# A decoder layer with a new order of its stages, ten matmuls on ones at the beginning, and finer waits around the first weight tile

## The edit

Four things are changed.

- Both layers follow a table. The one of layer 1 has the same 547 stages in another order, some of them close to their old places. Layer 2, which had a rule of slots, gets a table of its own. In the old rule slot 0 ran C.0, sign.1.0, rope.1.0, sign.1.1, B.1.1, rope.1.1, sign.1.2, D.0, B.1.2, rope.1.2, scale.0, A.2, ..., E.0; in the new table all of sign.1 stands behind E.0.
- VectorE writes ones into `yl`, and TensorE runs ten matmuls on them (128x128 by 128x512, f16) into bank Z ahead of the gate's matmuls. Their result is not read.
- The waits are finer. The gate's weights have a semaphore of their own, so that ScalarE waits for xT alone; the projection's three kinds of matmuls run one kind after the other within a half, and wait for `xl` and for `w_low` only where the kind begins that reads them.
- VectorE makes the low part of the first weight tile, GpSimd begins with the second.

The order of the loads changes too: the constants `pack16` before the last part of the first weights, W_z of group 0 before the later parts of group 1, and the first `w_kc_q` before W_z of group 3. A stage `busy` is defined in both layers; neither table has it.

```diff
--- before.py
+++ after.py
@@ -219,59 +219,73 @@
 
 LAYER_1 = """
-gate.0.0 gate.0.1 gate.0.2 conv.0.0.1 conv.0.0.2 conv.0.0.3 tap.0.0 split.2 conv.0.1.1 split.3 conv.0.1.2 pj.0.0.0
-tap.0.1 conv.0.1.3 conv.0.2.1 conv.0.2.2 pj.0.0.1 pj.0.1.0 pj.0.1.1 conv.0.2.3 gate.0.3 gate.0.4 conv.0.3.1 tap.0.2
-conv.0.3.2 split.4 pj.0.2.0 split.5 conv.0.3.3 conv.0.4.1 tap.0.3 pj.0.2.1 conv.0.4.2 pj.0.3.0 silu.0.0 pj.0.3.1
-conv.0.4.3 pj.0.4.0 pj.0.4.1 split.6 tap.0.4 silu.0.1 split.7 pj.0.5.0 tap.0.5 conv.0.5.1 conv.0.5.2 conv.0.5.3
-conv.0.6.1 split.8 split.9 tap.0.6 silu.0.2 pj.0.5.1 tap.0.7 conv.0.6.2 conv.0.6.3 pre.0 conv.0.7.1 pj.0.6.0
...
+gate.0.0 gate.0.1 tap.0.0 gate.0.2 conv.0.0.1 pj.0.0.0 conv.0.0.2 split.2 conv.0.0.3 pj.0.0.1 pj.0.1.0
+gate.0.3 gate.0.4 pj.0.1.1 tap.0.1 split.3 split.4 pj.0.2.0 conv.0.1.1 conv.0.1.2 pj.0.2.1 split.5 conv.0.1.3 conv.0.2.1
+pj.0.3.0 conv.0.2.2 conv.0.2.3 tap.0.2 pj.0.3.1 conv.0.3.1 conv.0.3.2 pj.0.4.0 tap.0.3 pj.0.4.1 conv.0.3.3
+conv.0.4.1 pre.0 silu.0.0 conv.0.4.2 conv.0.4.3 conv.0.5.1 tap.0.4 pj.0.5.0 split.6 conv.0.5.2 conv.0.5.3 split.7
+conv.0.6.1 conv.0.6.2 conv.0.6.3 tap.0.5 pj.0.5.1 conv.0.7.1 pj.0.6.0 split.8 conv.0.7.2 silu.0.1
+pj.0.6.1 split.9 tap.0.6 pj.0.7.0 silu.0.2 pj.0.7.1 conv.0.7.3 tap.0.7 kv.0 silu_q.0 conv.1.0.1 knorm.0 squares.0
...
+LAYER_2 = """
+A.0 rope.0.0 sign.0.0 B.0.0 rope.0.1 rope.0.2 split_q.2 sign.0.1 B.0.1 sign.0.2 B.0.2 A.1 C.0 rope.1.0 split_k.2
+B.1.0 D.0 rope.1.1 B.1.1 scale.0 A.2 B.1.2 split_q.3 E.0 rope.1.2 sign.1.0 split_o.0 B.2.0 F.0 rope.2.0 split_q.4 C.1
+sign.1.1 B.2.1 D.1 scale.1 sign.1.2 sign.2.0 rope.2.1 B.2.2 A.3 E.1 rope.2.2 sign.2.1 rope.3.0 G.0 split_o.1 B.3.0
+rope.3.1 split_k.4 B.3.1 C.2 sign.2.2 F.1 rope.3.2 sign.3.0 split_q.5 split_o.2 D.2 scale.2 B.3.2 A.4 rope.4.0
+split_q.6 G.1 E.2 C.3 split_k.6 B.4.0 F.2 B.4.1 sign.3.1 B.4.2 sign.3.2 sign.4.0 D.3 rope.4.1 rope.4.2 A.5 sign.4.1
+G.2 B.5.0 E.3 scale.3 split_o.3 B.5.1 C.4 sign.4.2 rope.5.0 F.3 sign.5.0 B.5.2 D.4 rope.5.1 rope.5.2 A.6 G.3
+split_o.4 sign.5.1 B.6.0 split_o.5 E.4 sign.5.2 sign.6.0 scale.4 C.5 rope.6.0 sign.6.1 F.4 split_q.7 D.5 B.6.1
...
+def stages(table):
+
+    for word in table.split():
         name, *numbers = word.split(".")
         yield (name, *map(int, numbers))
...
@@ -393,10 +408,14 @@
             kind, g, c = tiles[n]
             eng.wait_ge({"z": s_pz, "pj": s_pp}[kind], (8 if kind == "pj" else HG) * g + c + 1)
 
+        def low_made(eng, n):
+
+            eng.wait_ge(*((g_wl, n) if n else (d_wl, 1)))
+
         def tile_split(eng, n):
 
             eng.wait_ge(a_wh, n + 1)
-            eng.wait_ge(g_wl, n + 1)
+            low_made(eng, n)
 
         def wait(eng, sem, n):
             if n > 0:
@@ -409,6 +428,8 @@
                     l, dst, n = ((l_wk, 0, KG), (l_wv, KG, HG), (l_wq, KG + HG, KG))[part]
                     if g >= 2:
                         tile_split(sp, place["pj", g - 2, dst + n - 1])
+                        if g == 2 and part == 0:
+                            tile_split(sp, 0)
                     sp.dma_start(wp[g % 2][:, dst:dst + n], a["W_qkv"][g, :, dst:dst + n]).then_inc(l[g % 2], 16)
 
                 def load_z(g):
@@ -422,20 +443,24 @@
                     sp.dma_start(wo, a["W_out"][g]).then_inc(l_wo, 16)
 
                 sp.dma_start(xT, a["xT"]).then_inc(l_xT, 16)
-                sp.dma_start(wba, a["W_ba"]).then_inc(l_xT, 16)
+                sp.dma_start(wba, a["W_ba"]).then_inc(l_wba, 16)
                 load_qkv(0, 0)
                 sp.dma_start(e.packs["pack32"], a["pack32"]).then_inc(l_32, 16)
                 load_qkv(0, 1)
+                sp.dma_start(e.packs["pack16"], a["pack16"]).then_inc(l_16, 16)
                 load_qkv(0, 2)
-                sp.dma_start(e.packs["pack16"], a["pack16"]).then_inc(l_16, 16)
-                for part in range(3):
-                    load_qkv(1, part)
+                load_qkv(1, 0)
                 load_z(0)
+                load_qkv(1, 1)
+                load_qkv(1, 2)
                 sp.dma_start(xacc, a["x"]).then_inc(l_x, 16)
                 load_o(0)
-                for g in range(2, GRP):
-                    for part in range(3):
-                        load_qkv(g, part)
+                load_qkv(2, 0)
+                load_qkv(2, 1)
+                load_qkv(2, 2)
+                load_qkv(3, 0)
+                load_qkv(3, 1)
+                load_qkv(3, 2)
                 load_z(1)
                 load_o(1)
                 sp.dma_start(e.ctx_rows[:, 0], a["ctx"]).then_inc(l_ctx, 16)
@@ -444,10 +469,10 @@
                 sp.dma_start(e.wkv, a["w_kc_kv"]).then_inc(l_ctx, 16)
                 sp.dma_start(e.wkr, a["W_kr"]).then_inc(l_ctx, 16)
                 load_z(2)
+                sp.dma_start(e.wkq, a["w_kc_q"][0]).then_inc(e.first_wkq, 16)
                 load_z(3)
                 tile_split(sp, place["pj", GRP - 1, 7])
                 sp.dma_start(e.wq_in, a["WqT"][0]).then_inc(e.first_wq, 16)
-                sp.dma_start(e.wkq, a["w_kc_q"][0]).then_inc(e.first_wkq, 16)
                 load_o(2)
@@ -463,15 +488,24 @@
             def _(pe):
                 FA, FB, FC, X, Y, Z = B[:6]
 
+                def stay_busy(n):
+
+                    for _ in range(n):
+                        pe.matmul(Z, yl[:, 0, 0, :], yl[:, 0].rearrange("p h t -> p (h t)"), start=True, stop=True)
+
                 def gate_(n):
 
                     if n == 0:
-                        pe.wait_ge(l_xT, 32)
+                        pe.wait_ge(d_busy, 1)
+                        stay_busy(10)
+                        pe.wait_ge(l_xT, 16)
+                        pe.wait_ge(l_wba, 16)
                         for t in range(NT):
                             for k in range(DC):
                                 ins = pe.matmul(B[0][:, t * 32:(t + 1) * 32], xT[:, k, t * P:(t + 1) * P], wba[:, k, :],
                                                 start=(k == 0), stop=(k == DC - 1))
                         ins.then_inc(p_ba, 1)
+                        stay_busy(0)
                     if n == 3:
                         pe.wait_ge(d_pre, 9)
                         pe.wait_ge(l_32, 16)
@@ -514,15 +548,16 @@
                                         start=True, stop=True)
                     ins.then_inc(p_kr, 1)
 
-                def split_parts(n):
-
-                    tile_split(pe, n)
+                def project(bank, tile, ks):
+                    n = place[tile]
                     high, low = (w[n % RING].rearrange("p (k m) -> p k m", k=DC) for w in (wh, wl))
-                    return (high, xh), (high, xl), (low, xh)
-
-                def project(bank, tile, ks):
-                    for k in ks:
-                        for part, (w, x) in enumerate(split_parts(place[tile])):
+                    pe.wait_ge(a_wh, n + 1)
+                    for part, (w, x) in enumerate(((high, xh), (high, xl), (low, xh))):
+                        if n == 0 and part == 1:
+                            pe.wait_ge(d_xl, 1)
+                        if part == 2:
+                            low_made(pe, n)
+                        for k in ks:
                             ins = pe.matmul(bank, w[:, k, :], x[:, k, :], start=(k == 0 and part == 0),
                                             stop=(k == DC - 1 and part == 2))
                     return ins
@@ -542,7 +577,6 @@
                     if half == 0:
                         if f == 0 and c == 0:
                             pe.wait_ge(a_xh, 1)
-                            pe.wait_ge(d_xl, 1)
                         if c < 2 and f >= 2:
                             pe.wait_ge(a_z, f * 4 + (c - 5))
...
@@ -934,7 +972,7 @@
                         act.wait_ge(e.first_wq, 16)
                     act.activation(e.wq_parts[0][u], e.wq_in[:, u], ACT.Copy).then_inc(e.wq_high, 1)
 
-                act.wait_ge(l_xT, 32)
+                act.wait_ge(l_xT, 16)
                 act.activation(flat(xh), flat(xT), ACT.Copy).then_inc(a_xh, 1)
                 for n in range(2):
                     split_tile(n)
@@ -1123,8 +1161,11 @@
                         norm.statistics(dve, row, c)
                         norm.apply(dve, row, row, c)
 
+                dve.memset(yl[:, 0], 1.0).then_inc(d_busy, 1)
                 dve.wait_ge(a_xh, 1)
                 dve.tensor_tensor(xl, xT, xh.bitcast(F32), ALU.subtract).then_inc(d_xl, 1)
+                dve.wait_ge(a_wh, 1)
+                dve.tensor_tensor(wl[0], raw_tile(0), wh[0].bitcast(F32), ALU.subtract).then_inc(d_wl, 1)
                 run(dve, dict(gate=gate_, conv=conv, at=at_, ssq=ssq_, knorm=knorm, kk=kk, jac=jac, expand=expand, turn=turn,
                               lev_y=lev_y, lev_t=lev_t,
                               solve1=solve1, solve2=solve2, ksqs=ksqs, outs=outs, ot_gate=ot_gate,
@@ -1221,8 +1262,7 @@
                     pool.tensor_tensor(e.wq_parts[1][u], e.wq_in[:, u], e.wq_parts[0][u].bitcast(F32),
```

(58 more changed lines are left out.)

35 lines of the change are left out of this document (22 added, 13 removed).

## The program it belongs to

```python
def gated_delta_attention(h):                    # layer 1: 16 value heads, 8 key heads, 128 wide
    q, k, v = split(silu(causal_conv4(h @ W_qkv)))
    z = h @ W_z; beta = sigmoid(h @ W_b); g = -exp(A_log) * softplus(h @ W_a + dt_bias)
    q = l2norm(repeat(q, 2)) * 128 ** -0.5; k = l2norm(repeat(k, 2))
    for t in range(256):                         # done in two chunks of 128 rows
        S = S * exp(g[t])
        S = S + k[t] (x) ((v[t] - k[t] @ S) * beta[t])
        o[t] = q[t] @ S
    return (rmsnorm(o) * norm_weight * silu(z)) @ W_out

def latent_attention(h, c):                      # layer 2: 16 heads
    q = rope((h @ Wq.T) per head @ w_kc_q)       # 384 wide
    c = rope(c)
    p = softmax((q @ W_qr) @ (c @ W_kr).T)
    return ((p @ c) @ w_kc_kv.T) @ Wo.T

def ternary_ffn(h):                              # layer 3: 2048 wide
    hq = round_to_int8_steps(standardise(h))
    return (silu(hq @ sign(W_g).T) * (hq @ sign(W_u).T)) @ sign(W_d).T

x = layernorm(x + gated_delta_attention(x))
x = layernorm(x + latent_attention(x, ctx))
x = layernorm(x + ternary_ffn(x))
```

## Baseline

| what | value |
| --- | --- |
| time of the kernel before | 414.25 us median of 3 runs (411.84 to 456.18) |
| profiled execution, its own time | 413.53 us |
| span of its slowest core (core 2) | 411.8 us, granted clock 0.964 |
| spans of the eight cores | 405.7 to 411.8 us, granted clock 0.988 to 0.964 |
| PE busy | 371.8 us (90% of the span), 3023 matmuls |
| DVE, ACT, POOL busy | 233.1, 234.8, 248.6 us (57%, 57%, 60%) |
| HBM read | 47.01 MB, 115 GB/s over the span |

### Its profile

One profiled execution on the slowest core, in us unless ns is written; L12 is line 12 of the kernel. 1 busy time (PEld: TensorE's weight loads), 2 busy tenths in 40 slices (PEclk: granted clock), 3 DMA queues, 4 the chain that ended last, 5 costly groups with the idle time before them and its releaser, 6 DMA issues. The chain is left out here.

```text
span 411.8 us, 7946 instructions; the slowest of 8 cores (405.7 to 411.8 us)
## 1 busy us (share of the span) xinstructions
PE 371.8 (90%) x3023; PEld 303.3 (74%) x3023; DVE 233.1 (57%) x464; ACT 234.8 (57%) x496; POOL 248.6 (60%) x216
## 2 busy tenths in 40 slices
...
DMA packets 11702, 48.05 MB, mean 117 GB/s; under 512 B 1296, under 2 KB 1808, under 8 KB 9872
## 3 DMA queue, kind: packets, MB, share of 16 engines
...
HBM read 47.01 MB, written 0.52 MB: 115 GB/s over the span
## 5 line engine op out<-in xcount | busy, mean ns | idle before, releaser
L526 PE MATMUL bank<-xh,w_high 128*128 128x256 f32 x192 | 63.5, 331 | 6.6 <-POOL w_low L1147 3.0
L1147 POOL TENSOR_TENSOR w_low<-wp,w_high 128x512 fp32r<-128x512 f32 x32 | 40.6, 1282 | 29.7 <-ACT w_high L834 29.5
L526 PE MATMUL bank<-xl,w_high 128*128 128x256 f32 x192 | 57.6, 300 | 0.0
L526 PE MATMUL bank<-xh,w_low 128*128 128x256 f32 x192 | 57.5, 299 | 0.0
L1647 POOL TENSOR_TENSOR rot<-rot 128x1024 f32<-128x1024 f32 (+1 forms) x16 | 29.5, 1848 | 34.9 <-DVE rot L1562 34.9
L526 PEld LDWEIGHTS bank<-xh,w_high 128*128 128x128 f32 x192 | 39.9, 208 | 8.0 <-issue 5.5
L526 PEld LDWEIGHTS bank<-xl,w_high 128*128 128x128 f32 x192 | 40.3, 210 | 0.1
L526 PEld LDWEIGHTS bank<-xh,w_low 128*128 128x128 f32 x192 | 40.2, 209 | 0.0
L769 PE MATMUL bank<-wo,at 128*128 128x512 f32 x64 | 33.7, 621 | 0.0
L622 PEld LDWEIGHTS bank<-tc,mneg 128*128 128x128 f16 x448 | 17.1, 99 | 12.6 <-DVE tc L1038 7.1
L1002 DVE SCALAR_TENSOR_TENSOR yv<-bank,pack,yv 128x255 f32<-128x255 f32 (+2 forms) x48 | 22.8, 478 | 5.5 <-ACT yv L843 4.7
...
## 6 DMA issues: line engine op xcount, KB each, us to landing
...
```

Source lines behind the costliest of these rows:

```text
L526: ins = pe.matmul(bank, w[:, k, :], x[:, k, :], start=(k == 0 and part == 0), stop=(k == DC - 1 and part == 2))
L1147: pool.tensor_tensor(wl[n % RING], raw_tile(n), wh[n % RING].bitcast(F32), ALU.subtract).then_inc(g_wl, 1)
```

## Measured

The edit hardly moved the run time (-0.43%).

The changed kernel takes 412.94 us (median of 20 runs, 409.94 to 425.44), the kernel before 413.87 us over 20 runs. The ratio of the two is 0.9957, with a 95% interval of 0.9939 to 0.9976: 1.8 us faster, clear of the noise, and a quarter of the 7.5 us that were forecast. In some executions the cores of one die show a lower granted clock and take longer, whatever the kernel; ratios leave those executions out, core means leave out the cores of such a die (under 0.945), and the thirteen undisturbed executions of the changed kernel have a median of 411.44 us.

A forecast was written before the change was run, and what follows sets the result against it. TensorE was taken to bound the kernel, 371.8 of 411.8 us busy. About 3 us at the start, 4 at layer 2's entry and 0.5 between 40 and 80 us sum to 7.5 from about 413.5: 406.0 us, range 398.5 to 412.5.

The forecast's parts named there:

- The start: Before and into the first projection: finer waits 1.4 us, raised clock 0.5, shorter gate wait about 1; together about 3 us.
- a clock raised by the ten matmuls: At the start: the ten matmuls fill idle time and raise the clock under the gate's matmuls, counted 0.5 us.
- a shorter wait behind the gate's last step: At the start: the 1.84 us wait shrinks by about 1 us, the step standing earlier in ScalarE's queue.
- The rest of layer 1: Between 40 and 80 us: the new order shifts work, most lost clock stays; 0 to 2 us, counted 0.5.
- 8.4 us of lost clock between 40 and 80 us: In layer 1: granted clock 0.79, 8.4 us worth of full clock, most of which was expected to stay lost.
- The entry to layer 2: At transposes E.0: about 3 us of the 4.37 us wait back, plus 1 us of half clock; together 4 us.
- The slower side: Layer 1: TensorE waits on VectorE's Jacobi and convolution chain, half clock follows, 8 us more, 422 us; over 2% slower: 0.07.

## Review

### Why the prediction was wrong

The prediction was 406.0 us, with a range of 398.5 to 412.5; measured were 412.94 us, a ratio of 0.9957 (0.9939 to 0.9976) to the kernel before. The direction was right, the size wrong by a factor of four (1.8 us instead of 7.5).

**The main cause.** Layer 2's new order costs more than it saves. Put alone on the kernel before (with the first w_kc_q loaded early), it made it slower: 415.50 us, ratio 1.0062 (1.0029 to 1.0095). The rest of the change, with layer 2 in its old order, took 408.93 us, ratio 0.9895 (0.9863 to 0.9926). So 4.3 us are won at the start and in layer 1, and 2.6 us are given back in layer 2.

What gives them back is ScalarE waiting for loads. It splits the weights of layer 2 and makes the ternary signs of layer 3, in the order of the table, and between 284 and 345 us it never waited for a load on any core with the old order; with the new one it waited 5.9 to 17.4 us on each. TensorE, busy for 25 of 25 us between 285 and 310 on every core, was busy for 18.6 to 22.0. Two parts of this can be told apart. First, the split of the last w_kc_q (split_k.6) comes one pair of heads earlier, ahead of the copy that the next query stage waits for, and its load is not there yet. Moving this split back to about its old place removed that wait and brought the average core from 405.4 to 403.0 us and the time to 410.08 us. Second, the sign work is postponed, and SyncE, which issues all loads in order, may load signs only as ScalarE uses them up: its queue stood 51 us for sign work between 244 and 325 us instead of 10, with loads behind it whose buffers were free. This is read from the traces. The run that also moved one sign and a split of query weights back took 413.51 and 411.90 us: a good order for the signs isn't found, and which of them costs what stays open.

Point by point:

- **The start, forecast at 3 us.** The first projection was to start near 10.3 us and started at 10.4 on average, 1.4 us earlier. This step was right. The other 1.5 us of the forecast, 0.5 for a clock raised by the ten matmuls and 1 for a shorter wait behind the gate's last step, were not there: at the start of the second group's projection the lead was 1.2 to 1.4 us. The wait did shrink, from 1.84 to 0.71 us, but on the profiled cores the matmuls behind it ran 0.21 us apart where before they ran 0.12. Without the ten matmuls the second group's projection starts within 0.2 us of the same time and the kernel takes 412.1 us. They raise the clock for the gate alone, which isn't what the projection waits for, and in the 2.1 us of idle time behind it the granted clock falls from 1.0 to 0.5 (1.2 GHz) again. The Trainium skill (TensorE: Matmul & The Clock Gate, "HAM oscillation — how this bites in real kernels") describes such a fall in a wait for data; the trace agrees.
- **The rest of layer 1, forecast at 0.5 us.** It was too small: with the new layer 1, layer 2 starts 3.6 to 5.0 us earlier, so layer 1's new order brings some 2 to 3.6 us beyond the start. The forecast's 8.4 us of lost clock between 40 and 80 us was that of one of the two worst cores (0.79); the mean of the eight is 0.88, and 0.88 to 0.95 in the profiled executions with the new layer 1, so no steady gain of clock shows there. TensorE is busy 36.0 of these 40 us instead of 34.8, averaged over the cores. No run took it apart further.
- **The entry to layer 2, forecast at 4 us.** The mechanism was right: with the sign work of the second pair of heads behind the first pair's transposes (E.0), the wait of 4.37 us before them is gone and the clock stays at 1.00 where it was 0.69 and 0.73. On the old layer 1 this brought 3.3 us between the third and the fifth query stage.
- **The step that failed: the entry's gain was carried to the end.** The sum took the new order of layer 2 for its first slot and assumed that the other seven run as before. They didn't: on the old layer 1, 3.2 of the 3.3 us were gone one query stage later, in waits for loads. The place of each split and each sign in ScalarE's queue had to be held against the time at which SyncE can issue its load.
- **The slower side was named in the wrong layer.** The forecast put the risk on TensorE waiting for VectorE's chains in layer 1, 8 us more and an end at 422 us (which is 8 us on the kernel before, not on the forecast 406). The loss came from loads, in layer 2, and it was 2.6 us.
- **The slowest core.** When the changed kernel ran again, its average core gained 2.9 us and its time 2.2 (ratio 0.9947); the forecast had no term for this. The time is that of the slowest of eight, and the cores lie further apart with the new order of layer 2: their standard deviation is 4.2 to 4.5 us in the changed kernel and 3.7 us with that order alone, against 3.1 us in the kernel before and 2.4 us with the rest of the change alone.
